# Projection steps, first gate, squares and two probability copies moved in a fused attention and feed-forward kernel

**Profiler page.** The page is one execution under the profiler, slowest core; times in us unless marked ns, Lnnn a source line. Parts: engine busy times, 40 slices in busy tenths (PEclk is TensorE's granted clock), DMA queues, the critical chain, the costliest instruction groups (busy, mean ns, idle before and its releaser), DMA issues.

```text
span 3524.4 us, 95257 instructions
## 1 busy us (share of the span) xinstructions
PE 3227.6 (92%) x22800; PEld 2826.4 (80%) x22800; DVE 2493.3 (71%) x8929; ACT 2718.4 (77%) x6837; POOL 2188.3 (62%) x2716
## 2 busy tenths in 40 slices
PE   6999999999998799998998989998999889998996
PEld 6999999999998677777777777777777777777775
DVE  4666666666665777777778777777777777877775
ACT  5777777777776688887888877887888878888884
POOL 3444334334443687776777777776777767777772
PEclk9999999999999899999999999999999999999998
DMA  3111011011111000010000000010000000010000
GB/s 110 42 38 42 38 39 38 38 39 41 39 40 52 23 8 7 11 32 10 5 7 14 29 11 7 11 31 11 8 7 12 28 10 7 11 32 10 7 7 16
DMA packets 90045, 85.52 MB, mean 24 GB/s; under 512 B 57718, under 2 KB 69620, under 8 KB 88564
## 3 DMA queue, kind: packets, MB, share of 16 engines
q1 hardware_dynamic: 89588, 80.53, 7.0%
HBM read 24.85 MB, written 1.05 MB: 7 GB/s over the span
## 4 chain that ended last, share of the span: by engine, by line
PE 58%; issue 11%; ACT 9%; DVE 9%; POOL 8%; DMA 3%; ACTq 1%; SPq 1%; DVEq 1%; POOLq 0%
PE bank L1585 9%; PE bank L1473 7%; PE bank L1475 6%; PE bank L1474 6%; PE bank L462 6%; PE bank L1650 5%; PE bank L1673 5%; PE bank L1565 5%; POOL r_s L858 3%; PE bank L453 3%; DMA f_in<-x_cur 2%; ACT qk_raw L1057 2%; PE bank L1658 2%; PE bank L1641 2%; ACT p_e L519 2%
## 5 line engine op out<-in xcount | busy, mean ns | idle before, releaser
L519 ACT ACTIVATE p_e<-s_m,row_min 128x128 f32<-128x128 f32 (+2 forms) x2560 | 954.2, 426 | 9.2 <-DVE row_min L478 8.9
L478 DVE CUSTOM_DVE_ANT_0 s_m<-bank,mask_l,q_neg 128x128 f32<-128x128 f32 (+1 forms) x1536 | 498.5, 361 | 361.8 <-PE bank L1650 312.0
L860 POOL TENSOR_TENSOR rinv<-sfl,neg_half 128x8 f32<-128x8 f32 x376 | 670.2, 1783 | 0.0
L478 DVE CUSTOM_DVE_ANT_0 s_m<-bank,mask_w,sink_g 128x128 f32<-128x128 f32 (+1 forms) x1024 | 386.8, 415 | 379.3 <-PE bank L1475 257.5
L535 ACT ACTIVATE p_t<-bank 128x256 f32<-128x256 f32 (+2 forms) x1024 | 452.1, 441 | 148.0 <-PE bank L1658 68.1
L858 POOL TENSOR_TENSOR r_s<-turns 128x512 f32<-128x512 f32 x376 | 534.5, 1422 | 30.0
L1650 PE MATMUL bank<-f_arena 128*128 128x256 f32 (+1 forms) x1536 | 511.5, 416 | 20.6 <-issue 13.6
L1673 PE MATMUL bank<-v_both,p_t 128*128 128x65 f32 x3072 | 447.9, 269 | 78.6 <-DVE o_n L508 48.0
L1673 PEld LDWEIGHTS bank<-v_both,p_t 128*128 128x128 f32 x3072 | 410.0, 194 | 110.8 <-issue 72.3
L1585 PEld LDWEIGHTS bank<-v_both,p_t 128*128 128x128 f32 x3072 | 398.8, 192 | 52.0 <-ACT p_t L535 25.7
L1585 PE MATMUL bank<-v_both,p_t 128*128 (+1 forms) x3072 | 411.8, 270 | 3.3 <-DVE o_n L508 1.1
(11 more groups left out here) (178 smaller groups left out, 8091.8 us busy)
## 6 DMA issues: line engine op xcount, KB each, us to landing
w_stage<-wr_arena SPq DMA_DIRECT2D x40, 384.0 KB, 2.6
raw<-in_wqkv SPq DMA_DIRECT2D x7, 1536.0 KB, 6.1
w_stage<-wr_arena SPq DMA_DIRECT2D x40, 256.0 KB, 2.3
w_stage<-wg_arena SPq DMA_DIRECT2D x24, 384.0 KB, 2.6
raw<-v_both SPq DMA_DIRECT2D x192, 32.5 KB, 1.9
w_stage<-wg_arena SPq DMA_DIRECT2D x24, 256.0 KB, 2.3
wo_l<-in_wo_l SPq DMA_DIRECT2D x12, 256.0 KB, 2.9
f_in<-x_cur SPq DMA_DIRECT2D x24, 128.0 KB
```

Of the source, the lines that this page charges most:

```text
L478: nc.vector.tensor_tensor_reduce(out=a.s_m[h % a.ring][:, e * w:(e + 1) * w], in0=bank[B_S[t]][:, e * w:(e + 1) * w], in1=mask[e], scale=s ...
L519: last = nc.scalar.activation(a.p_e[h % a.ring][:, o:o + w], a.s_m[h % a.ring][:, e * w:(e + 1) * w], ACT.Exp, bias=row_min[:, c:c + 1], s ...
L860: nc.gpsimd.tensor_tensor(rinv[:, buf, :], sfl[:, buf, :], neg_half[:, 0:HC], ALU.pow).then_inc(lp_inv.sem, 1)
```

**Timings so far.**

- median of 3 runs: 3524.33 us (3522.7 to 3525.81)
- the profiled execution's own time: 3526.36 us
- its span: 3524.4 us
- TensorE matmul (PE) busy: 3227.6 us, 92%
- TensorE weight load (PEld) busy: 2826.4 us, 80%
- ScalarE (ACT) busy: 2718.4 us, 77%
- VectorE (DVE) busy: 2493.3 us, 71%
- GpSimd (POOL) busy: 2188.3 us, 62%
- mean granted TensorE clock: 0.98

**Reference program.**

```python
def attn_layer(x, Wqkv, qs, ksc, Wo):
    q, k, v = heads(x @ Wqkv)
    q, k = l2norm(q) * qs, l2norm(k) * ksc
    q = q * cos * scale + rotate_half(q) * sin * scale
    k = k * cos / scale + rotate_half(k) * sin / scale
    return local_attention(q, k, v) @ Wo
def ffn_layer(x, g, bln, W1, b1, W2, b2):
    xn = layernorm(x) * g + bln
    a, gate = jnp.split(xn @ W1 + b1, 2, -1)
    return a * jax.nn.gelu(gate, approximate=False) @ W2 + b2
for i in range(6):
    x = attn_layer(shift_tokens(x), ...) + x
    x = ffn_layer(shift_tokens(x), ...) + x
```

**Modification.** The first stream's chunks 1 to 3 are projected one step later each. ScalarE evicts the first gate block at step 14, where VectorE did. ScalarE's square of a q or k chunk moves from right behind the copy of that chunk to the end of the step, behind the p_t and o_t copies and ahead of the exponentials. At steps 22 and 23 of a double with feed-forward VectorE does the p_t copy. The code of these parts is the same otherwise; `behind` is an empty function in the first block.

```diff
--- before.py
+++ after.py
@@ -286,7 +286,7 @@
 
 
 
-        P_AT = {0: (2, 3, 4, 5, 8, 9), 1: (10, 11, 12, 13, 16, 17)}
+        P_AT = {0: (2, 4, 5, 6, 8, 9), 1: (10, 11, 12, 13, 16, 17)}
         T_AT = {0: (5, 7, 9, 11), 1: (13, 15, 17, 19)}
         X_AT, X_NEXT = 14, (1, 4)
 
@@ -366,6 +366,7 @@
             return [(u // 2 * 2 + e, 2 * u + e) for e in range(2)]
 
         F_STAT, F_NORM, F_TURN, F_GELU = 7, 9, 12, 22
+        F_RELIEF = (22, 23,)
         F_GATE, F_UP, F_DOWN = (14, 16, 18), (24, 26, 28), 30
         F_BANK = {"turn": B_R, "gate": (B_R, B_R, B_R), "up": (B_R, B_R, B_R), "down": B_R}
         W_HI_AT, W_LO_AT, W1_AT = (10, 18), (11, 19), 27
@@ -520,7 +521,7 @@
                                                 ACT.Exp, bias=row_min[:, c:c + 1], scale=-1.0)
                 last.then_inc(a.exped.sem, 1)
 
-        def att_act(act, a, it, where, spans, before, beside, sink, dve_turn):
+        def att_act(act, a, it, where, spans, before, beside, behind, sink, dve_turn):
             steps, there = where
             for i in steps:
                 before(i)
@@ -544,6 +545,7 @@
                     act.wait_ge(a.ot.sem, a.ot.after(it, p + 1))
                     act.wait_ge(a.y.sem, a.y.after(it, p - 1))
                     nc.scalar.activation(o_t[:, p % 2, :], o_turned, ACT.Copy).then_inc(a.o_sb.sem, 1)
+                behind(i)
                 if a.ahead > 2:
                     exponentials(act, a, it, i + a.ahead - 1, there, spans)
 
@@ -1022,7 +1024,7 @@
                         if kind == "turn" and i == AX_AT:
                             keep_xt(b + 1)
 
-                    att_act(act, A, it, span(A, kind == "first", kind == "last"), A_SPANS, side, nothing, True, even)
+                    att_act(act, A, it, span(A, kind == "first", kind == "last"), A_SPANS, side, nothing, nothing, True, even)
 
                 all_groups(act, first, last, body)
 
@@ -1055,14 +1057,17 @@
                     act.wait_ge(lp_dve.sem, lp_dve.after(hs, n - 1))
                     act.wait_ge(lp_sq.sem, lp_sq.after(hs, n - 1))
                     nc.scalar.activation(qk_raw[:, n % 2, :], bank[B_P][:, :], ACT.Copy).then_inc(lp_act.sem, 1)
-                    act.wait_ge(lp_act.sem, lp_act.after(hs, n + 1))
-                    act.wait_ge(lp_sum.sem, lp_sum.after(hs, n - 1))
-                    nc.scalar.activation(sq[:, n % 2, :], qk_raw[:, n % 2, :], ACT.Square).then_inc(lp_sq.sem, 1)
                 else:
 
                     act.wait_ge(B.pv.sem, B.pv.after(it, 0 if z else -HC))
                     nc.scalar.activation(v_l[:, n % 2, z * HC:(z + 1) * HC, 0:HD],
                                          bank[B_P][:, :].rearrange("p (h d) -> p h d", d=HD), ACT.Copy).then_inc(lp_act.sem, 1)
+
+            def square(z, n, it):
+                hs = it * 2 + z
+                act.wait_ge(lp_act.sem, lp_act.after(hs, n + 1))
+                act.wait_ge(lp_sum.sem, lp_sum.after(hs, n - 1))
+                nc.scalar.activation(sq[:, n % 2, :], qk_raw[:, n % 2, :], ACT.Square).then_inc(lp_sq.sem, 1)
 
             def keep_chunk(z, c, it):
                 hs = it * 2 + z
@@ -1091,6 +1096,12 @@
                 act.wait_ge(f_aff.sem, f_aff.after(fi, 1))
                 nc.scalar.activation(fx_hi[:, :], f_x[:, :], ACT.Copy).then_inc(f_hi.sem, 1)
 
+            def first_gate(fi, b):
+                act.wait_ge(f_yp.sem, f_yp.after(fi, 0))
+                act.wait_ge(f_gp.sem, f_gp.after(fi, 1))
+                n = FB[0][1]
+                nc.scalar.activation(f_g[0:n, 0, :], bank[b][0:n, :], ACT.Identity, bias=b1_c[0:n, 1:2]).then_inc(f_ge.sem, 1)
+
             def gelu(fi):
                 act.wait_ge(f_ge.sem, f_ge.after(fi, NF))
                 nc.scalar.activation(f_g[:, 0:NF - 1, :], f_g[:, 0:NF - 1, :], ACT.Gelu)
@@ -1118,6 +1129,8 @@
                             shift_x(it + 2, e)
                         if fi is not None and i + e * LH == F_TURN:
                             affine(fi, F_BANK["turn"])
+                        if fi is not None and i + e * LH == F_GATE[0]:
+                            first_gate(fi, F_BANK["gate"][0])
                         if place == "end" and i + e * LH in W_HI_AT:
                             z = W_HI_AT.index(i + e * LH)
 
@@ -1128,7 +1141,13 @@
                                 act.wait_ge(f_ap.sem, f_ap.after(fi, NF))
                             split_w1(l)
 
-                    att_act(act, B, it, span(B, first, last), B_SPANS, start, side, False, none)
+                    def squares(i):
+                        for z, ahead, n, _ in events(i, not last):
+                            if n in QK:
+                                square(z, n, it + ahead)
+
+                    att_act(act, B, it, span(B, first, last), B_SPANS, start, side, squares, False,
+                            lambda i: fi is not None and i + e * LH in F_RELIEF)
 
             shift_x(0, 0, False)
             split_qkv(0, 1)
@@ -1138,6 +1157,8 @@
                 if (z, n) == (1, 4):
                     break
                 project(z, n, 0)
+                if n in QK:
+                    square(z, n, 0)
                 if c4 is not None:
                     keep_chunk(z, c4, 0)
             act.wait_ge(lw2.sem, 16 * (NF + 2))
@@ -1350,7 +1371,7 @@
                         if s == F_NORM:
                             normed(fi)
                         for j in range(NF):
-                            if s == F_GATE[j]:
+                            if s == F_GATE[j] and j > 0:
                                 gate(j, fi, F_BANK["gate"][j])
                             if s == F_UP[j]:
                                 gated(j, fi, F_BANK["up"][j])
@@ -1389,7 +1410,8 @@
 
                     att_dve(dve, B, it, span(B, first, last), ((mask_l[:, 0:P],) * 2, (mask_l[:, P:288], mask_l[:, 288:288 + P + LOCAL])),
                             lambda t, h: q_neg[:, t, h:h + 1],
-                            lambda h: 3.0e38, normed_queries, side, behind, False, B_SPANS, none)
+                            lambda h: 3.0e38, normed_queries, side, behind, False, B_SPANS,
+                            lambda i: fi is not None and i + e * LH in F_RELIEF)
 
             def turned_first(z, c):
                 t = c % 2
```

**Effect.** New time over old: 1.0079, so slower.

The changed kernel takes 3550.69 us (median of 4 runs, 3545.64 to 3554.62) against 3523.66 us before: ratio 1.0079, 95% interval 1.0066 to 1.0092. It is 27 us slower; 47 us faster was forecast.

A forecast was written before the change was run, and what follows sets the result against it. TensorE, busy nine tenths of the time, was taken as the bound, so only removing its waits helps. First gate 21, Gelu 16 and squares 10 us sum to 47 us saved: 3477 us, with 3442 to 3508 holding it 8 times in 10.

The forecast's parts named there:

- the hole of the Gelu step: TensorE's wait while table load and Gelu hold ScalarE before the p_t copy; waits for such copies total 28.4 us in 22.
- Gelu term: In the Gelu step, VectorE's copies and a chunk projected there remove most of TensorE's wait: 0.7 us a double, 16 us.
- The risk named for the other side: In projecting steps, later squares hold VectorE's in-order sums, delaying o_n: 110 us cost, about 3535 us; slower given 0.08.
- First gate: At step 15, TensorE's wait for VectorE's gate eviction (41.7 us in 22 waits) shrinks: 0.9 us a double, 21 us saved.
- That VectorE would be the next thing in the way: At step 15, TensorE's next stop waits for VectorE's o_n; taking 0.74 us off VectorE gives back at least that.
- Squares moved to the end of the step: Ahead of the p_t copy: copy comes 0.63 us earlier, saving a third of TensorE's 31.5 us wait, 10 us.

**Why the prediction was wrong.**

The main cause of the slowdown is the shift of the first stream's chunks by one step. It puts the copy of the fourth chunk (projected at step 22 of a double) behind Gelu on ScalarE, VectorE's rotation of that chunk and its o_n (the scaled attention output, whose reading frees a PSUM bank) behind this copy, and TensorE's next matmuls with the values, which need that bank, behind o_n: a stop of 3.7 us where it was 1.3. It was measured three ways. With the steps put back in the changed kernel the time fell from 3550.7 to 3499.5 us (51 us); with the shift alone in the old kernel it rose by 56 us; with the shift kept and Gelu moved behind the chunk's copy on ScalarE it fell by 40.5 us. The rest of the change, shift left out, gains 26 us (ratio 0.9923, 0.9906 to 0.9939). 51 lost and 26 gained are the 25 to 27 us by which the kernel is slower.

Point by point:

- The forecast took the shifted chunk for a gain: TensorE work put into the hole of the Gelu step. This is the step that failed. TensorE did its part early, but the chunk must be copied out by ScalarE, and in the new step that copy stands behind table load and Gelu (1820.17 to 1822.94 in the trace after). VectorE rotates the chunk ahead of o_n in its own order, so o_n waited for Gelu too, and TensorE for o_n: 3.7 us, where it had waited 1.3 us for p_t. The forecast had written down that p_t was behind Gelu and missed that the new chunk's copy would be as well. Its Gelu term (16 us for VectorE's two copies and this chunk together) thus had the wrong sign for the chunk, which costs 51 to 56 us.
- The risk named for the other side was that the later squares hold VectorE's sums, so that o_n comes late. It was right in the engine, wrong in the reason. It was o_n that came late, its waits 40.8 to 147.8 us, but the later squares are not what made the kernel slower: with these put back it took 3552.3 us, no change. The total of these waits is no measure of the loss either: it is 122.1 us with the steps put back, in a kernel 51 us faster, and 93.0 us with gate and copies alone. The long stops are what the shift added. The forecast gave a slower kernel 8 in 100.
- First gate, forecast 21 us, and Gelu, forecast 16 with the chunk in its step: together 37 us. With just the gate and the two copies the old kernel gained 30.6 us (3524.44 to 3493.84). Without the chunk, the sum is about right; how it divides is not known. That VectorE would be the next thing in the way held at step 15 after the change; TensorE's two stops there:

```profile
1799.59 0.63 PE L1663 MATMUL bank<-ident,r_s 128*128 128x128 f32 x4 [0.58 <-ACT wg_arena L1103]
...
1801.92 0.63 PE L1695 MATMUL bank<-v_both,p_t 128*128 128x65 f32 x4 [1.38 <-DVE o_n L509]
```

 They are 1.96 us, where the stops for gate and o_n before were 1.68 and 0.39 us: the gate's wait became one for o_n. With gate and copies alone the o_n stop of the step is 1.32 us in the same double and the gate's is gone.
- Squares moved to the end of the step, so that the p_t copy comes earlier, forecast 10 us: nothing measurable. The p_t waits did fall (31.4 us with the squares in their old place, 7.4 with them moved, shift undone in both), but the waits for o_n rose from 93.0 to 122.1 us. One wait was traded for another. The shift alone, squares in their old place, takes the same p_t waits to 6.9 us too.
- The granted clock, left out of the forecast, is a large part of the loss. Of the 420 stretches of 5 us from 1300 to 3400 us, 23 had a clock under 0.9 before, 45 after and 28 with the steps put back; stretch length times missing clock sums in them to 36, 69 and 31 us. Set beside the kernel with the steps put back, the changed one has a span longer by 47 us (3548.2 against 3501.2). TensorE is busy 19 us longer with the same 22800 matmuls (3233.5 against 3214.4) and stands idle 28 us longer (314.7 against 286.8, span less busy time). The low clock does not explain the 40.5 us that Gelu behind the copy gave back: there 48 stretches were still low, 60 us, and TensorE's busy time was nearly as long (3229.8), but its idle time fell to 278.6 us.

What stays open: with Gelu behind the copy the kernel is still 11 us above the one with the steps put back. Waits do not explain it. Those for r_n, GpSimd's normalized chunk, are 20.8 us against 9.2, but TensorE's idle time as a whole is 8 us shorter (278.6 against 286.8). It is busy 15 us longer with the same matmuls, and the missing clock is 60 us against 31, which points to the clock; no run isolated it. Nor were gate and copies told apart.

**What to carry to other kernels.**

When work is moved into another engine's idle time, follow it through every engine that handles it afterwards: here the matmuls fitted the hole, and their eviction landed behind the very instruction that had made the hole. On engines that work in order, what matters is not how busy the step is but what stands ahead of the item that the critical engine waits for: swapping two neighbours on ScalarE was worth 40.5 us. The wait totals of single lines, which the change did cut, went over to the next line in the queue. And where a stop is followed by a lower clock, TensorE's busy time for the same matmuls has to be compared too, beside its waits.

**What the runs showed of the hardware.**

VectorE's rotation of a chunk, 0.68 us in most places (median 0.685), took 1.74 us in the changed kernel behind Gelu, where GpSimd's sum of two tiles (r_s, from 1823.48) had started just ahead of it (1823.55). In the kernel where Gelu follows the copy it took 0.68 us, and r_s came later (from 1811.49). Each engine's work is the same in both. The order of the starts goes with who is slow. From 1300 to 3400 us in the changed kernel, 122 of these two-input VectorE instructions started ahead of the r_s that they overlap: they took 0.68 to 0.69 us, and r_s 1.67 to 1.82. The 112 that started behind it took 1.53 to 1.80 us. An r_s that met none of them took 1.26 to 1.29 us. The Trainium skill (GPSIMD Engine Reference, Specifications) says that GpSimd's way into SBUF is shared with VectorE and that VectorE instructions with two SBUF inputs contend for it; the rotation has two, and the trace agrees, 1.74 against 0.68 us, though no run here took GpSimd's work away to prove it.

The granted clock does not follow the length of a single stop. With Gelu behind the copy, 15 of 17 stops of 1.71 us had a granted clock under 0.9 in the 6 us behind them, and none of five stops of 2.1 us had; nor had any of the 22 stops of up to 1.3 us with the steps put back. What decides it was not tried.

ScalarE's table load took 1.28 us each way around Gelu. The Trainium skill (ScalarE: Activation LUTs, What ACT_TABLE_LOAD costs) has 1283 ns for it, and the trace agrees. The same passage adds a drain of about 1380 ns to every switch, and there the trace differs: the exponentials ended at 1820.15, the load ran from 1820.17 to 1821.45 and Gelu began at 1821.46, so this switch cost the load alone. The copy (1822.94) and the square (1823.55) that stand between Gelu and the load for the exponentials (1824.20) needed none: only the step from Gelu to Exp did.
